# Attention with a Mamba block on one core: row maxima begun twelve steps ahead, the state's product behind the value matmuls

## The edit

AHEAD goes from 10 to 12, so that the matmuls and reductions of the row maxima run twelve steps ahead of their half block instead of ten. K_PARTS, K_MR and K_QR follow from it: the split into `mparts` moves from steps 6 and 22 of a slot to 4 and 20, the fill "mr" from 8 and 24 to 6 and 22, the copy of its result into the queries from 9 and 25 to 7 and 23. The first half block makes six pairs of the second next one instead of five. The fill "st" becomes the last of its step and is issued behind the step's value matmuls; VectorE's add into S moves one step later, to K_Y + 1.

```diff
--- before.py
+++ after.py
@@ -67,7 +67,7 @@
 ATANH = (0.24393908557512392, 0.21398560403658082, 0.28620207414998045, 0.39998711246772783, 0.666666790264323, 2.0)
 
 
-AHEAD = 10
+AHEAD = 12
 PAIRS = STEPS // 2
 K_PARTS_FIRST, K_MR_FIRST, K_QR_FIRST = PAIRS, PAIRS + 1, PAIRS + 2
 K_PARTS, K_MR, K_QR = STEPS - AHEAD, STEPS - AHEAD + 2, STEPS - AHEAD + 3
@@ -143,7 +143,7 @@
             if K == K_CB[c]:
                 out += [("cb", Bk, c)]
             if K == K_Y[c]:
-                out += [("y", Bk, c), ("st", Bk, c)]
+                out += [("y", Bk, c)]
         if K == K_YT:
             out += [("yT", Bk, 0), ("yT", Bk, 1)]
     if s < G:
@@ -162,6 +162,9 @@
             out += [("se1", b, 0)]
         if K == 7:
             out += [("se2", b, 0)]
+    if 0 <= Bk < G and K in K_Y:
+
+        out += [("st", Bk, K_Y.index(K))]
     return out
 
 
@@ -181,7 +184,7 @@
 
     if h:
         return [of] if (of := tiles_at(h, k)) is not None else []
-    early = {8: 0, 10: 1, 12: 2, 13: 3, 14: 4}
+    early = {8: 0, 9: 1, 10: 2, 12: 3, 13: 4, 14: 5}
     return [(1, k)] if k < PAIRS else [(2, early[k])] if k in early else []
 
 
@@ -1278,14 +1281,18 @@
                         max_pair(*of)
                 if s == 1 and K == 0:
                     e.wait_ge(w2_loaded, 16 * len(w_later))
-                for key in fills_at(s, K):
-                    fill(key)
+                fills = fills_at(s, K)
+                for key in fills:
+                    if key[0] != "st":
+                        fill(key)
                 if 0 <= s - 1 < G:
                     for m in range(CM):
                         if K == xbc_at(s - 1, m):
                             convolve(s - 1, m)
                 if s < G:
                     values(n)
+                if fills and fills[-1][0] == "st":
+                    fill(fills[-1])
 
             for j in range(NB):
                 qk(0, j)
@@ -1568,6 +1575,7 @@
                                                   cum16[:, c * NH:(c + 1) * NH].unsqueeze(2).to_broadcast([P, NH, HD]),
                                                   ALU.mult)
                         ins.then_inc(yt_ready, 1)
+                    if K == K_Y[c] + 1:
                         key = ("st", g, c)
                         e.wait_ge(filled, n_filled(key))
                         if first(g) and c == 0:
```

## The program it belongs to

```python
# layer 0: attention (D = 32 channels of q and k, N = 4096 positions)
q = einsum('dc,bcn->bnd', wq, xf) + bq ; k = einsum('dc,bcn->bdn', wk, xf) + bk[:, None]
attn = softmax(einsum('bnd,bdm->bnm', q, k), axis=-1)
v = einsum('dc,bcn->bdn', wv, xf) + bv[:, None]
x = gamma * einsum('bcn,bmn->bcm', v, attn).reshape(b, c, h, w) + x
# layer 1: layer norm over channels -> u; zxbcdt = u @ in_w.T; causal 4-tap convolution, silu
def step(state, inp):            # 4 heads of 64, state of 128, one scan over 4096 positions
    dt_t, x_t, B_t, C_t = inp
    dA = exp(dt_t * A)
    state = state * dA[:, :, None, None] + (dt_t[:, :, None] * x_t)[..., None] * B_t[:, None, None, :]
    return state, einsum('bhpn,bn->bhp', state, C_t)
y = (ys + Dp[None, None, :, None] * xs).reshape(b, L, 256) * silu(z)
y = y * rsqrt(mean(y * y, -1) + EPS) * rms_w
out_img = (y @ out_w.T)          # as an image
x = x + out_img * sigmoid(relu(mean(out_img) @ se1_w.T + se1_b) @ se2_w.T + se2_b)
```

## Where the time went without the edit

| | us |
|---|---|
| median of 3 runs | 3118.52 (3118.3 to 3119.95) |
| profiled execution, its own time | 3119.77 |
| its span in the trace | 3117.6 |
| TensorE busy | 2935.3 (94%) |
| VectorE busy | 2047.6 (66%) |
| ScalarE busy | 1924.6 (62%) |
| GpSimd busy | 1991.1 (64%) |
| granted TensorE clock, mean | 0.978 |

### Profiler output for the unedited kernel

The page is one execution under the profiler, slowest core; times in us unless marked ns, Lnnn a source line. Parts: engine busy times, 40 slices in busy tenths (PEclk is TensorE's granted clock), DMA queues, the critical chain, the costliest instruction groups (busy, mean ns, idle before and its releaser), DMA issues. The chain is left out here.

```text
span 3117.6 us, 62448 instructions
## 1 busy us (share of the span) xinstructions
PE 2935.3 (94%) x20696; PEld 2263.6 (73%) x20696; DVE 2047.6 (66%) x3577; ACT 1924.6 (62%) x3806; POOL 1991.1 (64%) x3087
## 2 busy tenths in 40 slices
PE   6889999999999999999999999999999999999974
PEld 3767777777767777777777777777777777777752
DVE  5556666666767666666676667676666667776553
ACT  2555666666656666666665666666666666666642
POOL 2446665677666676666676666576777666777753
PEclk9999999999999999999999999999999999999985
DMA  4111111111312112122221122122120111111021
GB/s 124 49 43 34 45 58 58 32 55 52 97 68 65 63 60 92 65 78 75 93 81 37 65 71 87 65 73 86 38 90 36 50 63 50 63 50 70 35 95 68
DMA packets 102512, 200.94 MB, mean 64 GB/s; under 512 B 18768, under 2 KB 41936, under 8 KB 97808
## 3 DMA queue, kind: packets, MB, share of 16 engines
q1 hardware_dynamic: 98192, 195.08, 18.4%
q10 hardware_dynamic: 4000, 1.86, 0.2%
HBM read 131.21 MB, written 64.75 MB: 63 GB/s over the span
## 5 line engine op out<-in xcount | busy, mean ns | idle before, releaser
L724 POOL TENSOR_TENSOR p_lo<-p,p_hi 128x512 f16<-128x512 f32 x1024 | 1201.4, 1181 | 747.7 <-ACT p_hi L887 598.5
L880 ACT ACTIVATE p<-p_et 128x512 f32<-128x512 f32 x1024 | 614.3, 600 | 603.3 <-PE p_et L1138 556.8
L1156 PE MATMUL acc<-v_hi,p_hi 128*128 128x257 f16 x4096 | 954.1, 273 | 2.6 <-DVE work L1456 1.5
L1158 PE MATMUL acc<-v_lo,p_hi 128*128 128x256 f16 x4096 | 952.2, 272 | 0.0
L1412 DVE TENSOR_REDUCE maxes<-p_mx 128x1 f32<-128x1024 f32 x508 | 619.8, 1220 | 321.2 <-PE p_mx L1117 321.1
L887 ACT ACTIVATE p_hi<-p 128x512 f16<-128x512 f32 x1024 | 646.2, 631 | 8.3
L1164 PE MATMUL acc<-v_hi,p_lo 128*128 128x257 f16 x4096 | 623.3, 274 | 16.4 <-POOL p_lo L724 16.4
L1156 PEld LDWEIGHTS acc<-v_hi,p_hi 128*128 128x128 f16 x4096 | 399.4, 98 | 128.8 <-issue 65.8
L1158 PEld LDWEIGHTS acc<-v_lo,p_hi 128*128 128x128 f16 x4096 | 400.5, 98 | 112.3 <-issue 43.3
L1164 PEld LDWEIGHTS acc<-v_hi,p_lo 128*128 128x128 f16 x4096 | 400.0, 98 | 69.9 <-POOL p_lo L724 17.6
L1138 PE MATMUL p_et<-qs,kst 98*128 98x256 f16 x2048 | 393.1, 273 | 3.6 <-ACT p L880 2.9
(11 more groups left out here) (214 smaller groups left out, 4160.3 us busy)
## 6 DMA issues: line engine op xcount, KB each, us to landing
work<-rows_d SPq DMA_DIRECT2D x32, 1024.0 KB, 4.9
xin<-in_x_dram SPq DMA_DIRECT2D x48, 512.0 KB, 5.0
xr<-in_x_dram SPq DMA_DIRECT2D x32, 512.0 KB, 3.7
x_d<-x1c SPq DMA_DIRECT2D x31, 512.0 KB, 3.0
og_d<-og SPq DMA_DIRECT2D x29, 512.0 KB, 2.7
mix_x<-x_d SPq DMA_DIRECT2D x25, 512.0 KB, 4.6
mix_o<-og_d SPq DMA_DIRECT2D x24, 512.0 KB, 5.5
out_dram<-mix_o SPq DMA_DIRECT2D x24, 512.0 KB, 3.0
```

Of the source, the lines that this page charges most:

```text
L724: e.tensor_tensor(p_lo[:, n % RING, :], p32[:, n % P32S, :], p_hi[:, n % RING, :], ALU.subtract).then_inc(lo_pool, 1)
L880: e.activation(p32[:, n % P32S, :], p_et[:, :], ACT.Exp).then_inc(exp_done, 1)
L1156: e.matmul(acc[:, t, 0:C + 1], p_hi[:, r, at:at + P], v_hi[:, 2 * k + kk, 0:C + 1], start=(k == 0 and kk == 0), stop=False)
L1158: e.matmul(acc[:, t, 0:C], p_hi[:, r, at:at + P], v_lo[:, 2 * k + kk, :], start=False, stop=False, skip_group_check=True)
```

## Forecast, written ahead of the run

The prediction took TensorE to bound the kernel: 39 us of its waits go and 13 us are given back, so 26 us are won, from 3118.5 to 3092 us, between 3078 and 3110 us.

## Timing with the edit

About level: a run takes 0.43% less time than it did.

The changed kernel takes 3106.08 us (median of 8 runs, 3099.45 to 3112.03) beside 3118.86 us before (median of 8 runs, 3116.72 to 3121.05). The ratio is 0.9957, with a 95% interval of 0.9948 to 0.9966: 13 us faster, half of the forecast 26. Among these eight runs, the four with a mean granted clock of 0.980 took 3099 to 3103 us and the four with 0.977 or 0.978 took 3109 to 3112 us; the profiled execution took 3103.39 us.

The account below looks back on a forecast made before the run.

Parts of the forecast that it names:

- TensorE's in-order program is the bound: TensorE is busy 2935.3 of 3117.6 us; its idle time can be won, and the change reaches three of its waits.
- The state's product behind the value matmuls: Standing some 1.3 us (twelve matmuls) later, the state's product should nearly lose its 17.6 us wait for xw.
- The earlier split: With the maxima's product in step 6, its waits for mparts (17.4 us) and its PSUM bank (4.3 us) could go.
- The sum of what goes: TensorE's waits for xw, for mparts and for the maxima's product's bank could together go: 39.3 us.
- Given back: Transposes of step 9 may wait for the later add into S: 0.42 us in each of 32 blocks, 13 us.
- The queries' load: The load has three steps instead of five before its first use; priced at nothing.
- The strongest way to a slower kernel: TensorE stands 0.42 us for its bank in all 128 chunks: 54 us against 39 won, about 3133 us; slower 0.07.

## Review

### Why the prediction was half right

The forecast was 3092 us, 26 us won; 13 us were won, and the time of 3106 us lies in the stated range. **The main cause of the shortfall is the new place of the maxima's product.** Moved from steps 8 and 24 to 6 and 22, it meets the value projections of the next image in four of eight slots, and TensorE waits there for one of the two PSUM banks `pl` that the fills use in turn. With the product alone put back into steps 8 and 24, and everything else of the change kept, the kernel took 3080.3 us instead of 3106.1 us: the change is worth 39 us without the collision, and the collision costs 26.

Point by point:

- *TensorE's in-order program is the bound, and its waits are what can be won.* Right. VectorE, ScalarE and GpSimd stay at 62 to 66% and no work changed. The sum of TensorE's waits and of the time lost in stretches of low clock (an estimate from the granted clock of stretches of 10 us) roughly follows the spans: against the kernel before, the profiled span of the changed kernel is 16.3 us shorter, its waits are 11.7 us less (161.3 to 149.6) and its loss by the clock 3.1 us less (16.8 to 13.7).
- *The state's product behind the value matmuls loses its wait for xw, 17.6 us.* Right, 1.5 us remain. But with this move alone the kernel took 3106.8 us, 12 us less, and the wait for mparts, most of it in step 24, rose from 17.4 to 29.5 us: a small VectorE instruction of the split took 0.88 us instead of 0.17 us at the median there.
- *The earlier split removes the wait for mparts, 17.4 us, and the one for the bank, 4.3 us.* Right, 3.2 and 0 us remain.
- *The sum of what goes is 39 us.* The three waits fell by 34.6 us in the changed kernel (39.3 to 4.7). That the kernel with the maxima's product put back is 39 us faster than before, the same figure as the sum, is partly luck: the cost of the later add is already in it, and a part is clock rather than wait. All its waits together fell by 26.8 us (161.3 to 134.5) and the loss in stretches of low clock by 8.3 us (16.8 to 8.5).
- *Given back: 13 us, by the add into S one step later.* This step failed. The list of what is given back was short of its largest item. The argument looked at who had used the bank before the maxima's product in step 6, and found that one done; it did not look at who needs that bank, and the other one, next. In steps 6, 7 and 23 that is a value projection, which needs the bank of the fill two places ahead of it, and VectorE had not read that fill yet: TensorE stood 1.97 us at one place for the decay product (a chunk's product of C and B, times the decays), 2.65 us at another for the cast into the queries, 19.8 us more over the span than before. With the clock and other waits the collision costs 26 us. The add itself was priced somewhat high: the fills that wait for it stand 6.7 us in all, of which about 4 us are new. The move of the state's product also brought 4.7 us that the list did not have: the first value matmul of a half block waits for VectorE's reading of the accumulator 6.2 us in 24 places instead of 1.5 us in 3 (5.9 us with that move alone, 1.8 us with AHEAD 12 alone); why was not traced.
- *The queries' load has three steps instead of five.* Rightly priced at nothing: no wait for it is among TensorE's waits.
- *The strongest way to a slower kernel: VectorE is late for the add in all 128 chunks.* It did not happen. The way in which a kernel did get slower was another: AHEAD 12 without the move of the state's product took 3138.9 us, 20 us more than before, with the projections' waits, the xw waits still there, 11.6 us more waiting for the reductions, and by the estimate 10 us more lost to the clock.

The Trainium skill, page "Perfetto Trace Analysis", section "Optimization Strategy", says that a gap which repeats on the engine that should be saturated can mean too little SBUF or PSUM for the next tile. The trace agrees: the repeated gaps here, 1.5 to 2.2 us in five places and 0.4 to 2.65 us in twelve others, all end when VectorE has read one of the two `pl` banks.

What stays open: between the changed kernel and the one with the product put back the profiled spans differ by 24.3 us (3101.3 and 3077.0). The sums of TensorE's waits differ by 15.1 us (149.6 and 134.5; the projections' 19.8 us are gone, a few other waits are longer), the losses in stretches of low clock by 5.2 us (13.7 and 8.5). The remaining 4 us were not traced further.

### What to carry to other kernels

When a small product moves to another step of a static schedule in which few buffers are used in turn, list every fill for two places behind the new spot, in every kind of slot, not only in the common one: it shifts which buffer each of them gets and whose reader it waits for. A slot table by kind (with and without the occasional work) can show that before a run. A wait that goes is not yet a gain of its length: with the state's product alone moved, the wait for xw fell by 15.9 us, the one for mparts rose by 12.1 us elsewhere, and the kernel won 12 us, so read all the waits of the engine again after a change.

### What the runs showed of the hardware

Some short waits were followed by a lower clock. The eight matmuls of a value projection take 1.99 us at a granted clock of 1.00. In the kernel with AHEAD 12 alone seven projections waited 1.7 to 2.7 us, and in five of them the eight matmuls behind the wait took 2.9 to 3.7 us, in stretches of 10 us whose mean granted clock was 0.83 to 0.95; ahead of two of the five the clock had been low already (a stretch of 0.73, one of 0.64). In the changed kernel six waited that long, and one was followed so:
```profile
453.21 3.62 PE L1105 MATMUL pl<-wvT_sb,xin 128*128 128x256 f32 x8 [1.98 <-DVE mt L1564]
```
The stretches around it; with the maxima's product put back, all three had 1.00:
```profile
440.00:450.00 10.00, 10.00 (x74) 7.60 (x73) 6.46 (x13) 5.52 (x10) 8.23 (x21) 1.00 0.13 53
450.00:460.00 10.00, 7.60 (x37) 5.64 (x35) 4.34 (x6) 4.44 (x9) 7.25 (x8) 0.83 0.06 16
460.00:470.00 10.00, 10.00 (x77) 8.51 (x76) 5.18 (x7) 5.83 (x13) 4.82 (x6) 1.00 0.14 52
```
Not every wait of this size was followed so: in the changed kernel the clock stayed at 1.00 around the waits at 1199.03 and 1348.77 us. The Trainium skill, page "TensorE: Matmul & The Clock Gate", section "What's actually happening", says that the clock has two states, 1.2 and 2.4 GHz; 0.83 is then a stretch of which a part ran at the lower one. No run here took the clock's share away by itself.

A small VectorE instruction can take five times its usual time when GpSimd works beside it. The one of the split into mparts took 0.17 us or, when long, mostly about 0.9 us. All its instances above 0.3 us, 18 of 64 in the kernel before and 46 of 64 with the state's product alone moved, ended 0.01 to 0.03 us after a GpSimd instruction had ended. One of them, in the latter kernel, ended at 1245.87 us, the GpSimd instruction at 1245.85 us:
```profile
1244.69 1.16 POOL L727 TENSOR_TENSOR p_lo<-p,p_hi 128x512 f16<-128x512 f32 x1
```
```profile
1244.93 0.94 DVE L1426 TENSOR_SCALAR mcol<-mcol 128x2 f32<-128x2 f32 x1
```
This fits a VectorE instruction that waits for GpSimd's to end; no run tested it, and six short instances ended while a GpSimd instruction went on.
